# A perceiver layer: the rounding of the down weights all in the first stage, two pieces at a time, and the folding mixed with the queries

## What was changed

All 32 pieces are rounded in the first stage, as 16 pairs. A pair is loaded, rounded and stored as one block; ScalarE takes the magnitudes of a pair (an Abs that reads the upper halves of the float32 words as bfloat16), where VectorE masked the sign bit before. The shifted weights are written over the raw ones and the rounded ones over the magnitudes, so a pair's buffer of magnitudes is free once the pair is stored. The folding of the first four heads stands between the transposes, and from then on TensorE does the folding of two heads and one 128-column part of the queries in turn. ScalarE's work, in one order, is mixed to match. The heads are loaded from ScalarE's queue, without the repeated load of the first four at the end. The last stage rounds no piece and loads all 32 rounded ones.

```diff
@@ -356,11 +355,9 @@
         m_sb = sb(st, "m_sb", [P, 2, R])
         fold = big[:, DT:2 * DT, :]
         qr = sb(st, "qr", [P, 2, N])
-        w = sb(st, "w", [P, 2, BLK, BLK])
-        c = sb(st, "c", [P, 2, BLK, BLK], BF16)
-        shifted = sb(st, "shifted", [P, BLK, BLK])
-        q = sb(st, "q", [P, 2, BLK, BLK], BF16)
-        most = sb(st, "most", [P, BLK // 2, BLK], BF16)
+        w = sb(st, "w", [P, 2, 2, BLK, BLK])
+        c = sb(st, "c", [P, 2, 2, BLK, BLK], BF16)
+        most = sb(st, "most", [P, 2, BLK // 2, BLK], BF16)
...
+
+                def load(n, v):
+
+                    sp.wait_ge(w_free.sem, w_free.at(n))
+                    sp.dma_start(w[:, v, :, :, :], a["down"][bass.ds(2 * n, 2)]
+                                 .rearrange("m p j o -> p m j o")).then_inc(w_in[v].sem, 16)
+
+                def store(n, v):
+                    sp.wait_ge(q_ready.sem, q_ready.at(n + 1))
+                    sp.dma_start(down_q[bass.ds(2 * n, 2)].rearrange("m p e -> p m e"),
+                                 c[:, v, :, :, :].rearrange("p m j o -> p m (j o)"))\
+                        .then_inc(q_stored[v].sem, 16)
+
+                for n in range(2):
+                    load(n, n)
+                for n in range(2, PAIRS):
+                    load(n, n % 2)
+                    store(n - 2, n % 2)
+                    if n >= 5 and n - 5 < 4:
+                        first.load(sp, a, n - 5)
+                for n in range(PAIRS - 2, PAIRS):
+                    store(n, n % 2)
                 sp.wait_ge(end_made.sem, END_ROPED)
                 sp.dma_start(end_d, first.end_kr[:, 0, :]).then_inc(end_made.sem, 16)
...
-                def piece(u, i):
-
-                    k = 2 * i + u
-                    dve.wait_ge(w_in[u].sem, w_in[u].at(i + 1))
-                    magnitudes(dve, w[:, u, :, :], c[:, u, :, :]).then_inc(order.sem, order.one())
+                def pair(n, v):
+
+                    dve.wait_ge(c_ready.sem, c_ready.at(n + 1))
+                    largest(dve, order, c[:, v, :, :, :], most[:, :, :, :], amax[:, :, :], order)
                     dve.wait_ge(order.sem, order.so_far())
-                    largest(dve, order, c[:, u, :, :], most[:, :, :], amax[:, u, :], order)
+                    block_scales(dve, order, amax[:, :, :], p2[:, :, :], low_e[:, :, :], top[:, :, :],
+                                 low[:, :, :])
+                    dve.tensor_tensor(out=c[:, v, :, :, :], in0=c[:, v, :, :, :],
+                                      in1=over_middle(low_e[:, :, :], BLK), op=ALU.max)\
+                        .then_inc(order.sem, order.one())
                     dve.wait_ge(order.sem, order.so_far())
-                    block_scales(dve, order, amax[:, u, :], p2[:, u, :], low_e[:, u, :], top[:, u, :],
-                                 low[:, u, :])
-                    shift(dve, order, w[:, u, :, :], c[:, u, :, :], over_first(low_e[:, u, :], BLK),
-                          shifted[:, :, :], shifted_ready)
-                    dve.wait_ge(shifted_ready.sem, shifted_ready.at(k + 1))
-
-                    dve.wait_ge(q_stored[u].sem, q_stored[u].at(i))
-                    rounded(dve, order, shifted[:, :, :], c[:, u, :, :], q[:, u, :, :],
-                            over_first(top[:, u, :], BLK), over_first(low[:, u, :], BLK), q_ready)
-
-                base, per = order.so_far(), 2 * (1 + 5 + 4 + 1 + 2)
-                with dve.Fori(0, DNE // 2) as i:
+                    dve.scalar_tensor_tensor(out=w[:, v, :, :, :], in0=c[:, v, :, :, :], scalar=W_SHIFT,
+                                             in1=w[:, v, :, :, :], op0=ALU.mult, op1=ALU.add)\
+                        .then_inc(order.sem, order.one())
+                    dve.wait_ge(order.sem, order.so_far())
+                    dve.scalar_tensor_tensor(out=c[:, v, :, :, :], in0=c[:, v, :, :, :], scalar=-W_SHIFT,
+                                             in1=w[:, v, :, :, :], op0=ALU.mult, op1=ALU.add)\
+                        .then_inc(w_free.sem, 1)
+                    dve.wait_ge(w_free.sem, w_free.at(n + 1))
+                    dve.tensor_tensor(out=c[:, v, :, :, :], in0=c[:, v, :, :, :],
+                                      in1=over_middle(top[:, :, :], BLK), op=ALU.min)\
+                        .then_inc(order.sem, order.one())
+                    dve.wait_ge(order.sem, order.so_far())
+                    dve.tensor_tensor(out=c[:, v, :, :, :], in0=c[:, v, :, :, :],
+                                      in1=over_middle(low[:, :, :], BLK), op=ALU.max)\
+                        .then_inc(q_ready.sem, 1)
+
+                base, per = order.so_far(), 2 * (4 + 1 + 4 + 1 + 1 + 1)
+                with dve.Fori(0, PAIRS // 2) as i:
                     order.start(base + i * per)
-                    for u in range(2):
...
+                def magnitude(n):
+
+                    v = n % 2
+                    act.wait_ge(w_in[v].sem, w_in[v].at(n // 2 + 1))
+
+                    act.wait_ge(q_stored[v].sem, q_stored[v].at(n // 2))
+                    act.activation(c[:, v, :, :, :].rearrange("p m j o -> p (m j o)"),
+                                   w[:, v, :, :, :].rearrange("p m j o -> p (m j o)")
+                                   .bitcast(BF16)[:, 1::2], ACT.Abs).then_inc(c_ready.sem, 1)
+
...
+                    for u in range(2):
+                        h = 2 * pair + u
+                        act.wait_ge(fold_done.sem, fold_done.at(h + 1))
+                        act.activation(fold[:, :, h * R:(h + 1) * R],
+                                       banks[6 + u][:, :].rearrange("p (c r) -> p c r", c=DT),
+                                       ACT.Copy).then_inc(fold_out.sem, 1)
+                        if h + 4 < H:
+                            load_head(act, h % 4, h + 4)
+
...
+                for i in range(NT // 2):
+                    transposed(i)
+                    if i == 0:
+                        for v in range(4):
+                            load_head(act, v, v)
+                    if i in (1, 2):
+                        small_out(i - 1)
+                        folded(i - 1)
+                act.wait_ge(turned.sem, turned.at(2 * NT))
+                for v in range(4):
+                    load_raw(v, v)
+                for n in range(2):
+                    magnitude(n)
+                for pair in range(2, H // 2):
+                    m = pair - 2
+                    small_out(pair)
+                    query_half(m, 0)
+                    if 2 * pair - 2 < PAIRS:
+                        magnitude(2 * pair - 2)
+                    absolute(m, (0, 1))
+                    folded(pair)
+                    query_half(m, 1)
+                    send_query(m)
+                    if 2 * pair - 1 < PAIRS:
+                        magnitude(2 * pair - 1)
+                    absolute(m, (2, 3))
+                for m in range(H // 2 - 2, H // 2):
+                    for hf in range(2):
+                        query_half(m, hf)
+                    send_query(m)
+                    if m + H // 2 < PAIRS:
+                        magnitude(m + H // 2)
+                    absolute(m, (0, 1, 2, 3))
 
             @block.tensor
             def _(pe):
...
+                def query_half(m, hf):
+
+                    n = 2 * m + hf
+                    if n == 0:
+                        pe.wait_ge(turned_out.sem, turned_out.at(2 * NT))
+                    pe.wait_ge(fold_out.sem, fold_out.at(2 * m + 2))
+
+                    pe.wait_ge(query_out.sem, query_out.at(n - 3))
+                    for j in range(DT):
+                        ins = pe.matmul(banks[n % 4], fold[:, j, m * P:(m + 1) * P],
+                                        hq_t[:, j, hf * 512:(hf + 1) * 512],
+                                        start=j == 0, stop=j == DT - 1)
+                    ins.then_inc(query_done.sem, 1)
+
+                for i in range(NT // 2):
...
+                    if i in (1, 2):
+                        small(i - 1)
+                        folding(i - 1)
+                for pair in range(2, H // 2):
+                    small(pair)
+                    query_half(pair - 2, 0)
+                    folding(pair)
+                    query_half(pair - 2, 1)
+                for m in range(H // 2 - 2, H // 2):
                     for hf in range(2):
-                        n = 2 * m + hf
-
-                        pe.wait_ge(query_out.sem, query_out.at(n - 3))
-                        for j in range(DT):
...
-                def load_raw(k):
-
-                    sp.dma_start(w[:, k % 2, :, :], a["down"][DNE + k]).then_inc(part_in[k % 2].sem, 16)
-
-                for k in range(2):
-                    load_raw(k)
                 for m in range(1, NIC):
...
-                    if m > 1:
-                        sp.wait_ge(w_rounded.sem, w_rounded.at(m - 1))
-                        load_raw(m)
                     if m <= 4:
```

(171 more changed lines are left out.)

14 lines of the change are left out of this document (removed).

## The computation

```
def reference(x, ctx_512, ...):
    x = x + _L0_xattn_ref(_layernorm(x), ctx_512, Wq, w_kc_q, w_kc_kv, W_qr, W_kr, Wo)
    x = x + _L0_attn_ref(_layernorm(x), wq, wk, wv, wo, gq, gk, gv, go)
    x = x + _L0_ffn_ref(_layernorm(x), w_gate, w_up, w_down)
...
    # cross attention: x is 32 x 32 x 1024, the context 32 x 257 x 256
    q_hk = (hidden_q @ Wq.T).reshape(b, s, H, K)
    q_big = jnp.einsum('bshk,hkq->bshq', q_hk, w_kc_q)
    q_r = jnp.einsum('bshq,hqr->bhsr', q_big, W_qr)
...
    # feed forward: I = 4096; blocks of 32 share a power of two
    def _mx_linear(x, w):
        return jnp.einsum('bsh,oh->bso', _q_act(x), _q_w(w))
    gate = _mx_linear(x, w_gate)
    up = _mx_linear(x, w_up)
    inter = jax.nn.silu(gate) * up
    return _mx_linear(inter, w_down)
```

## Baseline

| what | value |
| --- | --- |
| median of 3 runs | 1767.96 us (1757.0 to 1777.96) |
| profiled execution, its own time | 1776.84 us |
| its span | 1775.0 us |
| granted clock, mean | 0.892 |
| TensorE busy | 1453.5 us (82%) |
| VectorE busy | 1319.2 us (74%) |
| ScalarE busy | 655.4 us (37%) |
| HBM read, written | 201.16 MB, 58.75 MB |
| VectorE in the first stage, 24 pieces, one full-width operation each at 1225, 1225, 698, 696, 692, 692 ns | about 7.2 us a piece with the smaller ones |
| last stage: first gate matmul, first down matmul | within 1360 to 1370 us, 1640.25 us |

### Its profile

How to read it: one execution, slowest core, us unless ns; L and a number is a source line. 1 busy time by engine, 2 the same in 40 slices (tenths; PEclk the granted TensorE clock), 3 DMA queues, 4 the chain that set the end, 5 groups by cost and what they waited for, 6 DMA issues and landing times. The chain is left out here.

```text
span 1775.0 us, 24574 instructions
## 1 busy us (share of the span) xinstructions
PE 1453.5 (82%) x6792; PEld 887.3 (50%) x6792; DVE 1319.2 (74%) x2498; ACT 655.4 (37%) x1289; POOL 115.9 (7%) x184
## 2 busy tenths in 40 slices
PE   4999976878778878777999957788754988986998
PEld 3994444656656656653444424454431433334554
DVE  5897848999999999951988882668765999997111
ACT  3112355666576666640222222444331222223000
POOL 1000000000000000000000000000000323222000
PEclk7559988999899999988999977999977999988999
DMA  5789965536536545545545552010105351110111
GB/s 200 269 297 356 353 216 193 172 113 219 191 106 206 192 145 178 188 148 209 181 166 189 172 206 71 25 60 30 59 30 194 126 183 65 64 55 24 47 59 59
DMA packets 116250, 266.95 MB, mean 150 GB/s; under 512 B 11056, under 2 KB 40144, under 8 KB 113520
## 3 DMA queue, kind: packets, MB, share of 16 engines
q1 hardware_dynamic: 92016, 191.99, 31.6%
q10 hardware_dynamic: 24192, 74.46, 11.4%
HBM read 201.16 MB, written 58.75 MB: 146 GB/s over the span
## 5 line engine op out<-in xcount | busy, mean ns | idle before, releaser
L2101 PE MATMUL psum<-gu,x 128*128 128x512 bf16 x1024 | 233.2, 392 | 34.2 <-DVE silu L2044 21.8
L1364 PE MATMUL psum<-big,lat 128*128 128x512 f32 x512 | 223.7, 598 | 16.4 <-DMA lat<-latent_d 16.4
L2101 PEld LDWEIGHTS psum<-gu,x 128*128 x1024 | 102.9, 101 | 164.2 <-issue 51.8
L1364 PEld LDWEIGHTS psum<-big,lat 128*128 128x128 f32 x512 | 97.7, 192 | 137.1 <-issue 137.1
L1081 PE MATMUL psum<-at_t,kr 128*128 128x512 f32 x256 | 129.1, 651 | 42.1 <-ACT at_t L966 42.1
L1062 PE MATMUL psum<-kr_t,qs 128*128 128x257 f32 x512 | 117.5, 381 | 7.7 <-ACT qs L926 5.1
L1749 PE MATMUL psum<-big,xq_t 128*128 128x512 bf16 x384 | 96.2, 408 | 26.6 <-DVE x L1698 20.9
L658 PE MATMUL psum<-big 128*128 128x512 f32 x256 | 112.4, 602 | 0.8 <-ACT big L580 0.8
L2130 PE MATMUL psum<-down,shared 128*128 128x512 bf16 x512 | 111.1, 379 | 0.2
L1984 ACT ACTIVATE mid<-mq 128x512 bf16 (+1 forms) x64 | 40.3, 630 | 191.1 <-POOL mq L283 191.1
L1062 PEld LDWEIGHTS psum<-kr_t,qs 128*128 128x128 f32 x512 | 95.5, 190 | 30.2 <-issue 12.8
(11 more groups left out here) (185 smaller groups left out, 2668.8 us busy)
## 6 DMA issues: line engine op xcount, KB each, us to landing
w<-in_gate_up SPq DMA_DIRECT2D x18, 1024.0 KB, 5.7
rows<-in_bit_w ACTq DMA_DIRECT2D x32, 512.0 KB, 8.0
big<-in_gate_up SPq DMA_DIRECT2D x16, 1024.0 KB, 8.9
gate_up_q<-q SPq DMA_DIRECT2D x32, 512.0 KB, 3.5
raw<-in_bit_w ACTq DMA_DIRECT2D x32, 512.0 KB, 6.1
gu<-gate_up_q SPq DMA_DIRECT2D x16, 1024.0 KB, 6.9
w<-in_down SPq DMA_DIRECT2D x26, 512.0 KB, 5.9
kv<-in_ctx SPq DMA_DIRECT2D x36, 256.0 KB, 3.3
```

The source lines that it names most:

```text
L1364: ins = pe.matmul(banks[2 * u + hf], lat[:, u, h, :], wo[:, h, hf * 512:(hf + 1) * 512], start=h == 0, stop=h == H - 1)
L2101: ins = pe.matmul(banks[2 * s + half], x3[:, t, c, :], gu[:, v, half:2 * PPC:2, c * P:(c + 1) * P], start=c == 0, stop=c == JL - 1)
```

## Measured

Change in run time: +3.3%.

The changed kernel takes 1826.95 us (median of four runs, 1821.35 to 1830.18) against 1767.76 us before. The ratio is 1.0328 with a 95% interval of 1.0282 to 1.0373: slower by 3.3%, 59 us, where 35 us less had been forecast. The profiled execution has a span of 1828.4 us. Single executions of the kernel before lie between 1757 and 1778 us, and the profiled one (1776.84 us) is near the upper end, so the spans of the profiles differ by 53.4 us and the medians by 59; where its quicker executions save their time is not known.

What follows compares the result with a forecast made beforehand. TensorE was to bound the last stage in place of VectorE (-38 us), while VectorE's rounding of pairs priced the first stage (+3 us): -35 us, from 1768 to 1733 us, range 1714 to 1752 us.

Steps and rivals of the forecast that it cites:

- The last stage would gain 38 us: Last stage: without pieces TensorE, at 222 to 225 us, replaces VectorE as limit; up to 43 us, less 5 for dips.
- The 5 us counted for remaining clock dips: Last stage: 5 us taken off the gain of up to 43 us for clock dips expected to remain.
- VectorE would need 11.3 us for a pair: First stage: pairs without magnitudes and with start-up costs halved take 11.3 us, so 181 us for 16 against 173 us before.
- The first stage would end between 8 us earlier and 20 us later: First stage: a third more pieces, rounded in pairs, move its end within that span; 3 us later was taken.
- The way to a slower kernel: First stage becomes a serial ring, 3 us wait per pair, dips halving the last stage's gain: 1797 us; slower given 0.03.
- TensorE would not be the limit of the first stage: First stage: TensorE was busy without a break, but half-clock head matmuls now mix with wide ones, so it should not limit.

## Afterwards

### Why the prediction was wrong

The main cause of the 59 us is one wait. In the changed kernel the load of a pair of pieces waits until the pair just ahead of it has left its buffer, although its own buffer was free one pair earlier. With that wait alone moved by one pair the kernel took 1725.46 us in place of 1826.95, 2.5% faster than the kernel before, and the first stage fell from 355.0 to 250.7 us. So the wait costs 101.5 us, and the rest of the change gives about 42.

- **The last stage would gain 38 us, as TensorE would take over from VectorE: right.** It took 239.3 us from the first gate matmul to the first down matmul, against 279.7 before: 40.4 us less. TensorE ran 992 matmuls at 0.218 us each without a break. The 5 us counted for remaining clock dips did not come as dips: the granted clock averaged 1.00 from 1500 to 1600 us, where it had been 0.93 while TensorE waited for VectorE. Without them 43 us had been forecast, 2.6 us more than came.
- **VectorE would need 11.3 us for a pair: right.** Its operations on a pair add up to 10.9 us, the two fused ones at 2.30 and 2.32 us in place of four at 1.225.
- **The first stage would end between 8 us earlier and 20 us later, 3 us later as a middle: wrong, and this is the step that failed.** It ended 94.7 us later. The term was worked out from the work of each engine and from the bytes, and took it that two buffers let the transfers run while VectorE rounds. But the load of pair n waits for a semaphore that is opened with 2 until it stands at n + 2, which is when pair n - 1 has left its buffer; this count was not worked out. In place of 11.3 us a pair took 18.7: magnitudes 1.9, rounding until the raw buffer is free 8.5, and then the load of the next pair and the store of the last one, 8.3 us, during which only 2.5 us of rounding were left to do.
- **The way to a slower kernel was a serial ring of load, magnitudes, rounding and store, with 3 us of wait a pair, ending near 1797 us: the ring came, but from another cause, larger, and with only 3% given to a slower kernel.** The wait was near 8 us a pair (123 us on VectorE over 16 pairs). The forecast named the magnitudes on an in-order ScalarE between query copies as a link of the ring. ScalarE's order was not what delayed it: with the order kept and the load in time, VectorE waited 20.0 us in all.
- **TensorE would not be the limit of the first stage: right.** It was busy for 181 us of the 290 in which pairs were rounded. It stood 75.7 us before the folding matmuls in wait for ScalarE, which was itself blocked in its one order by the late magnitudes. With the load in time it waited there for 16.1 us, and at the end of the stage for 17.1 us for VectorE.

With the load in time the time lies inside the range that was forecast (1714 to 1752), and the first stage, at 250.7 us against 260.3 before, came out 13 us better than its term of 3 us later, just outside the 8 us earlier that had been its best case. So the sum of works was sound to within 8 us (1733 against 1725.46) for a kernel with the load in time, and wrong for the kernel as it was written.

The trace of the changed kernel named the store as what the magnitudes waited for, in 169.2 of 184.2 us. With the store sent ahead of the load and the late wait kept, the kernel still took 1797.82 us, and the trace named the load (151.2 us). The Trainium skill says in "Perfetto Trace Analysis", section "Per-instruction lifecycle: what the profiler-reported window actually captures", that on a DMA the whole movement of data lies outside the window that is shown for its instruction, which is how a kernel can be slow while its DMA instructions look fast. The trace agrees: the load's instruction takes 0.37 us on SyncE's queue and its data land 5.8 us later as a median, so the cause had to be read from when the queue was let go, after 270.5 us of wait in all for VectorE's last read of a raw buffer, and not from the last arrival. The Trainium skill also counts "Double-buffer for performance" among the best practices ("Trainium Kernel Development and Optimization", section "Best Practices"). Here two buffers with the wait one turn late gave 18.7 us a pair, and the same two with the right wait 11.8.

Another run had the first stage of the kernel before, one piece at a time and magnitudes on VectorE, but with all 32 pieces in it, and the new last stage. It took 1778.15 us, and its first stage grew by 41.8 us, not by 94.7; so it is not the eight moved pieces in themselves that cost the time. What part of the 52.7 us between that run and the one with pairs and the load in time (1725.46 us) is due to the pairs, to ScalarE's magnitudes or to the mixed folding was not tried apart.

### What to carry to other kernels

Before a ring of buffers is priced by the busiest engine, write out for each wait which turn it waits for: take the number with which the semaphore was opened, and put n = 0, 1, 2 into the wait. If the load of turn 1 waits for turn 0 to leave its buffer while there are two buffers, the ring is serial, and a turn costs nearly the sum of transfer and work. In this trace the sign was that the engines and the DMA engines took turns: over the stage none was busy for more than 62%, and there were stretches with the DMA engines full and every engine idle. Then look at when the transfer was sent, not only at which transfer came last.

### What the runs showed of the hardware beyond that

VectorE and GpSimd held each other up. In the last stage of the kernel before, the first step of the maxima took 1296 ns on 512 elements, where the same form took 442 ns in the first stage. The timeline shows GpSimd's scaling (line 283) begin just ahead of it:

```profile
1381.97 0.69 DVE L179 TENSOR_SCALAR shared<-shared 128x1024 uint16<-128x1024 uint16 x1
1382.14 0.57 POOL L1970 TENSOR_TENSOR spare<-identb 128x1 f32<-128x1 bf16 x1 [2.19 <-DVE v L274]
1382.66 1.04 POOL L283 TENSOR_TENSOR mq<-v,bmax 128x512 bf16<-128x512 fp8e4 x1
...
1382.69 2.11 DVE L189 TENSOR_TENSOR shared<-shared 128x512 bf16<-128x512 bf16 x4
```

The last line holds four steps, the first of them the one of 1.31 us: it ends at 1384.00, 0.30 us after GpSimd's at 1383.70. GpSimd's own scaling takes 1.04 us there, as everywhere (1047 ns on average). The first two lines show the other direction: GpSimd's operation on one column takes 0.57 us and ends at 1382.71, just behind VectorE's at 1382.66; it takes 0.57 us in the eight steps with a piece and 0.195 us as a median of all 64. The Trainium skill describes this in "SBUF — State Buffer", section "Terms", where the shared port pair of VectorE and GpSimd is an exclusive lock held for a whole instruction, with the other engine fully blocked. The trace agrees with blocking rather than sharing: 0.44 us of work ends some 0.3 us after GpSimd has ended, though its record starts 1.0 us before that. It was a small term here: an estimate from these means is 8 x 0.85 = 7 us for the eight pieces that left the last stage.
